# Differential attention: where the value products of a unit stand among its scores on TensorE

## The diff under test

Before, the products of the side 0 stood behind the second score of a unit and those of side 1 behind the fourth. Now both stand behind the fourth. Nothing else differs, neither the number of instructions nor any wait.

```diff
-                    if n % 2 == 1 and w >= LAG:
-                        product(w - LAG, n // 2)
+                    if n == 3 and w >= LAG:
+                        for side in range(2):
+                            product(w - LAG, side)
```

## The program it belongs to

```
scores = einsum('bhtd,bhsd->bhts', q, k)            # 32 maps for each batch
attn_w = softmax(scores)                            # float32
aw     = attn_w[:, :, 0] - lam * attn_w[:, :, 1]    # pairs of maps
attn   = einsum('bhts,bhsd->bhtd', aw, v)
```

## Baseline

| what | value |
|---|---|
| time, median of 3 | 1981.34 us |
| profiled execution's own time | 1981.37 us |
| span of the profiled execution | 1979.6 us |
| PE busy | 1731.9 us (87%) |
| DVE busy | 1579.0 us (80%) |
| ACT busy | 1404.2 us (71%) |
| exponentials, L733, ACT | 2048, 1104.9 us busy, 598 ns each |
| row maxima, L585, DVE | 1024, 1175.1 us busy, 1216 ns each |
| between 300 and 1360 us: PE, DVE, ACT busy | 1031.98, 994.46, 994.68 of 1060 us |
| between 300 and 1360 us: output copies (`keep`, one a turn), L698 | 56, ACT idle 14.1 us before them |
| between 300 and 1360 us: granted TensorE clock | 1.00 of full speed |

### Its profile

How to read it: one execution, slowest core, us unless ns; L and a number is a source line. 1 busy time by engine, 2 the same in 40 slices (tenths; PEclk the granted TensorE clock), 3 DMA queues, 4 the chain that set the end, 5 groups by cost and what they waited for, 6 DMA issues and landing times. The chain is left out here.

```text
span 1979.6 us, 41448 instructions
## 1 busy us (share of the span) xinstructions
PE 1731.9 (87%) x15392; PEld 739.3 (37%) x15393; DVE 1579.0 (80%) x2306; ACT 1404.2 (71%) x2685; POOL 366.1 (18%) x591
## 2 busy tenths in 40 slices
PE   7798999999999999999999999997566538999991
PEld 5341222222222222222222222221455437888881
DVE  6588999999999999999999999992788744444446
ACT  4457999999999999998999999996111214444440
POOL 6650101011011010110101101000033332222220
PEclk9898999999999999999999999999766659999995
DMA  7665122112112112122212221101744212222217
GB/s 211 190 182 153 44 45 45 44 42 47 45 39 51 41 38 54 35 44 49 41 45 42 48 45 37 31 17 62 260 149 148 75 65 71 63 64 63 64 56 259
DMA packets 106594, 153.48 MB, mean 78 GB/s; under 512 B 23343, under 2 KB 72628, under 8 KB 106424
## 3 DMA queue, kind: packets, MB, share of 16 engines
q1 hardware_dynamic: 95672, 130.12, 25.1%
q0 software_dynamic: 6528, 16.89, 2.4%
q10 hardware_dynamic: 4224, 4.19, 0.6%
HBM read 90.32 MB, written 61.08 MB: 76 GB/s over the span
## 5 line engine op out<-in xcount | busy, mean ns | idle before, releaser
L585 DVE TENSOR_REDUCE a_negmax<-a_mps 128x1 f32<-128x1024 f32 x1024 | 1175.1, 1216 | 97.4 <-PE a_mps L443 96.5
L733 ACT ACTIVATE a_p<-a_ring 128x512 f32<-128x512 f32 x2048 | 1104.9, 598 | 69.4 <-PE a_ring L465 54.4
L478 PE MATMUL a_ring<-a_p,a_v 128*32 128x256 f32 x8192 | 656.7, 392 | 18.9 <-ACT a_oT L698 18.9
L465 PE MATMUL a_ring<-a_q,a_k 51*128 51x512 bf16 x2048 | 637.8, 384 | 17.9 <-DMA a_q<-a_mparts 12.5
L443 PE MATMUL a_mps<-a_k,a_q 48*128 48x512 bf16 x2048 | 630.6, 384 | 12.5 <-DMA a_v<-v_quads 9.3
L478 PEld LDWEIGHTS a_ring<-a_p,a_v 128*32 128x32 f32 x8192 | 163.7, 108 | 428.2 <-issue 250.1
L465 PEld LDWEIGHTS a_ring<-a_q,a_k 51*128 51x128 bf16 x2048 | 127.5, 94 | 474.7 <-ACT a_p L733 400.2
L377 POOL TENSOR_TENSOR a_mparts<-a_mrow,a_unit 16x128 bf16<-16x128 f32 x64 | 28.6, 448 | 1072.6 <-ACT a_mrow L690 1072.6
L1347 DVE TENSOR_SCALAR e_relu<-e_hps 128x512 f32<-128x512 f32 x73 | 50.5, 692 | 143.8 <-PE e_hps L1279 143.8
L1279 PE MATMUL e_hps<-e_xT,e_w 128*128 128x128 f32 x1168 | 148.5, 281 | 14.3 <-issue 13.1
L1279 PEld LDWEIGHTS e_hps<-e_xT,e_w 128*128 128x128 f32 x1168 | 137.4, 193 | 37.0 <-issue 33.0
(11 more groups left out here) (189 smaller groups left out, 1210.5 us busy)
## 6 DMA issues: line engine op xcount, KB each, us to landing
o_quads<-a_oT SPq DMA_DIRECT2D x32, 512.0 KB, 2.6
m_o<-o_quads SPq DMA_DIRECT2D x8, 2048.0 KB, 10.1
a_k<-k_parts SPq DMA_DIRECT2D x384, 32.0 KB
a_q<-q_parts SPq DMA_DIRECT2D x384, 32.0 KB
e_x<-x_rows SPq DMA_DIRECT2D x76, 129.5 KB, 2.1
v_quads<-p_vaug SPq DMA_DIRECT2D x8, 1024.0 KB, 5.8
a_v<-v_quads SPq DMA_DIRECT2D x32, 256.0 KB
c_yk<-y_pairs SPq DMA_DIRECT2D x8, 1024.0 KB, 7.5
```

The source lines that it names most:

```text
L465: pe.matmul(eps[e % 3][:], ks[q % NBUF][rows, f // 2, u % ST * P:(u % ST + 1) * P], qs[q % NBUF][rows, u // ST, f // 2, :], start=True, st ...
L478: last = pe.matmul(ops[32 * f:32 * f + VW, cols], vs[q % NBUF][:, i, (f // 2) * VW:(f // 2 + 1) * VW], probs[u % NPROB][:, f, cols], start ...
L585: dve.tensor_reduce(negmax[m % NMAX][:, col:col + 1], mps[i % 2][:], AX.X, ALU.max, negate=True).then_inc(mtaken[i % 2], 1)
L733: act.activation(probs[w % NPROB][:, f, :], eps[e % 3][:], ACT.Exp).then_inc(edone, 1)
```

## Measured

Run time went up by 4.8%.

The kernel after took 2075.88 us, the median of 4 runs (2073.88 to 2085.2), beside 1980.66 us for the kernel before in the same comparison: a ratio of 1.0484 with a 95% interval of 1.0466 to 1.0502, or 95 us more. The profiled execution has a span of 2073.2 us, against 1979.6 us.

A forecast was written before the change was run, and what follows sets the result against it. The prediction took a loop over the three score banks, 2.36 us a unit against 2.21, to bound the kernel. +77 us for the loop, +13 us for output copies and some 15 us given back led to 2056 us, range 2005 to 2095.

The forecast's parts named there:

- TensorE's order alone set the pace before: Attention, steady stretch before the change: TensorE's order sets the pace, 1.10 us twice a unit, 2.21 us in all.
- putting the sides together saves a passage each way: Attention unit: one passage from scores to products and one back fall away; TensorE alone would need about 1.99 us, not 2.21.
- the second side adds 0.45 us: Products in the attention: estimated 0.45 us between the two sides, the 0.57 us from products to next score less the passage.
- the fourth score waits for the first exponential: Three score banks: a loop through both sides and the next unit's first score, 2.36 us a unit, +77 us over 512 units.
- 2.36 us a unit: Loop over the score banks: 0.60 + 0.31 + 0.45 + 0.57 + 0.43 us, 0.15 us above the 2.21 us before.
- the first, from the first exponential's start to the fourth score: First term of the score-bank loop: the fourth score starts 0.60 us after the unit's first exponential.
- ScalarE's own need: Exponentials in the attention: ScalarE needs 4 x 0.54 us a unit, less than the loop's 2.36 us.
- 13 us for a later output copy: Once a turn the output copy waits for the later second side: +0.2 us over 64 turns, +13 us.
- 15 us for VectorE's slack and waits that overlap: Whole kernel: VectorE's slack and overlapping waits should give back some 15 us.
- The way to the faster side: Attention: second side follows much faster than 0.45 us, or ScalarE's lead hides the loop; about 1950 us; chance of faster 0.1.

## Looking back

### Why the prediction was right, and where it fell 20 us short

In the attention, a unit is four scores that TensorE writes to three PSUM banks in rotation, their four exponentials on ScalarE, and the products with V of an earlier unit in two sides of 256 of the unit's 512 query columns each. TensorE works in program order, and VectorE takes the maxima of the raw scores that stand in between.

The main cause: with both sides adjacent, a loop over the three score banks became longer than TensorE's own work. The fourth score waits until the unit's first exponential has freed its bank, both sides stand behind it, and only then comes the score that releases the next unit's first exponential. In a steady stretch a unit went from 2.21 to 2.40 us; 512 x 0.19 = 97 us, against 95 us measured.

- The prediction said that TensorE's order alone set the pace before, at 2.21 us a unit. That was right. The step from a side to the next score is 0.57 us in every steady unit, and the same after a side that had itself been held up by the output copy (917.50 to 918.07 in the trace of before), where the bank was free by then.
- That putting the sides together saves a passage each way, and that the second side adds 0.45 us, was right: it adds 0.43 us (the group of both is 1.07 us long, one is 0.64 us). TensorE alone could then do a unit in about 2 us (an estimate from its rows, 3 x 0.22 + 0.32 + 1.01 us; no run is free of the loop). A kernel with both sides adjacent and with exponentials and maxima of half the columns ran at 2.18 us, below the 2.21 us of before and still bound by the loop.
- That the fourth score waits for the first exponential and passes the wait over both sides to the next unit's first score, a loop that ScalarE's other exponentials can't hide, was right. Shortening the exponential by 0.21 us took 0.22 us from the unit, with TensorE's instructions unchanged. Parting the two sides by one score brought the unit back to 2.21 us once the maxima were halved: 1993.6 us, against 2063.5 us with adjacent sides and the same maxima. With whole maxima it did not: that kernel took 2138.9 us, since one side then stood between the two halves of a raw-score tile and made another loop, of 2.62 us. With both sides adjacent behind the second score the unit stayed at 2.39 us, so it is not the late place that costs. Halving the maxima alone left the unit at 2.40 us, so VectorE was not the cause.
- The size was short: 2.36 us a unit was forecast, 2.40 measured. The term that was mis-sized is the first, from the first exponential's start to the fourth score: 0.60 us was forecast, 0.65 us measured. It was worked out with exponentials 0.54 us apart, which is their busy time divided by their number (1104.9 us / 2048) in a kernel where TensorE fed them 2.21 / 4 = 0.55 us apart. Back to back they start 0.49 us apart: four that take 2.06 us give (2.06 - 0.60) / 3 = 0.49, and that row had been read. The trace of the kernel before has the second of those four, the first exponential of a unit, by itself in a narrow stretch (917.9 to 918.1 us):

```profile
917.73 0.60 ACT L733 ACTIVATE a_p<-a_ring 128x512 f32<-128x512 f32 x1
```

The fourth score starts at 918.39, 0.66 us after it by these rounded starts: the distance was there before the change. 512 x 0.04 = 20 us, the 20 us between the forecast of 2056 and the 2076 us measured. The same slip made ScalarE's own need 2.16 us a unit; it is 1.95 us.
- The prediction added 13 us for a later output copy at each turn of eight units and took off 15 us for VectorE's slack and waits that overlap. As a sum this held: what a turn takes beyond its eight units went from 1.37 to 1.32 us. The first of the two was right in kind: the copy waited longer, 37.6 in place of 17.2 us over the 64 turns, and the 18.9 us that TensorE had waited for the copy fell away. The 15 us had no row behind them, and that they fit is luck: no run isolates what came back. What the traces do show is a wait that the prediction did not name, TensorE's at the start of a turn for the turn's maxima, which a DMA puts in place: about 14 us of delay between 300 and 1360 us before, next to nothing after.
- The way to the faster side, that ScalarE's lead over the scores would hide the loop, did not happen. ScalarE has slack (0.34 us in each unit) but no lead can build up: three banks hold at most three scores, and the first exponential waits for a score that stands behind both sides.

On the clock: the granted clock between 300 and 1360 us was 1.00, the 2.4 GHz level, before and after, so a longer batch of products had nothing to win there. The Trainium skill, "Perfetto Trace Analysis", section "Matmul Optimizations", holds it important that matmuls run back to back in batches, because TensorE scales its power with utilization; no run here shows a gain from that.

### What to carry to other kernels

This is an inference from one kernel. When a producer in program order shares a few buffers with a consumer, add up the loop before moving work inside it: consumer's latency to the free buffer, the producer's work up to the next item it makes, and the hand-over back; divide by the items that one round of the loop covers, and compare with each engine's own time for one item. Batching other work on the producer makes the longest stretch between two items longer, even where it makes the producer's total shorter. Do it for every rotating buffer: here the scores' three banks gave 2.40 us for the four scores of a unit, and a block of products between two halves of one raw-score tile gave 2.62 us by another buffer. And take the spacing of back-to-back instructions from a stretch where nothing feeds them late.

### What was not expected of the hardware

- The exponentials' rows are 0.60 us long but start 0.49 us apart back to back, an overlap of 0.11 us. The Trainium skill, "ScalarE: Activation LUTs", section "What ACT_TABLE_LOAD costs", states an overlap of about 93 ns for back-to-back ACTIVATEs; the trace shows a little more.
- With one product side between the two halves of a raw-score tile the kernel took 2138.87 us, and with maxima of half the columns besides 1993.57 us: 145 us from a maximum that is 0.53 us shorter (0.69 in place of 1.22 us), on an engine, VectorE, that idled in both (busy for 909 and 595 of the 1060 us).
